# A selective scan whose decays move from two PSUM banks to four places in SBUF

## The diff under test

The decays stand in an SBUF tile with four places of 512 elements in place of two banks of PSUM. ScalarE waits for the recurrence four before, not two, and its program issues the decays four ahead of the recurrences. The VectorE memset of the first column of each sequence covers four places in place of two. The freed PSUM banks are not used for anything else.

```diff
-            AB, Y, TP, SLOTS = PS[:, 0:2], PS[:, 2:2 + NCH], PS[:, 6:8], 2
+            Y, TP, SLOTS = PS[:, 2:2 + NCH], PS[:, 6:8], 2
+            AHEAD = 4
+            AB = st.sb("AB", [P, AHEAD, G4])
...
-                        if n >= 2:
-                            act.wait_ge(h_ready, n - 1)
-                        act.activation(later(AB[:, n % 2, :]), later(tokens(E, c, g)), ACT.Exp, scale=AA[:, 2 * c, s:s + 1]).then_inc(decay_ready, 1)
+                        if n >= AHEAD:
+                            act.wait_ge(h_ready, n - AHEAD + 1)
+                        act.activation(later(AB[:, n % AHEAD, :]), later(tokens(E, c, g)), ACT.Exp, scale=AA[:, 2 * c, s:s + 1]).then_inc(decay_ready, 1)
...
-                    for n in range(NCH + 2):
+                    for n in range(NCH + AHEAD):
                         decay(n)
...
-                            if NCH * r + c + 2 < NCH * NROW:
-                                decay(NCH * r + c + 2)
+                            if NCH * r + c + AHEAD < NCH * NROW:
+                                decay(NCH * r + c + AHEAD)
...
-                    v.memset(AB.rearrange("p a (b t) -> p a b t", t=S)[:, :, :, 0:1], 0.0).then_inc(zeroed, 1)
+                    v.memset(AB[:].rearrange("p a (b t) -> p a b t", t=S)[:, :, :, 0:1], 0.0).then_inc(zeroed, 1)
...
-                            v.tensor_tensor_scan(H[:, r % 2, c], AB[:, n % 2, :], BU[:, r % 2, c], 0.0, ALU.mult, ALU.add).then_inc(h_ready, 1)
+                            v.tensor_tensor_scan(H[:, r % 2, c], AB[:, n % AHEAD, :], BU[:, r % 2, c], 0.0, ALU.mult, ALU.add).then_inc(h_ready, 1)
```

## The computation

```python
xz = x @ in_proj_w.T
u, z = xz[..., :di], xz[..., di:]
u = causal_conv4(u, conv_w, conv_b) * silu(z)
proj = u @ x_proj_w.T
delta, Bm, Cm = proj[..., :1], proj[..., 1:1 + ds], proj[..., 1 + ds:]
delta = softplus(delta @ dt_proj_w.T + dt_proj_b)
A = -exp(A_log)

def step(h, inp):
    ut, dt, Bt, Ct = inp
    dte = exp(dt)
    A_bar = exp(A[None] * dte[..., None])
    h = A_bar * h + Bt[:, None, :] * dte[..., None] * ut[..., None]
    yt = einsum('bis,bs->bi', h, Ct) + D * ut
    return h, yt
...
return y @ out_proj_w.T
```

## Where the time went without the edit

| | us |
|---|---|
| median of 3 runs | 2334.37 |
| the profiled execution, its own time | 2329.63 |
| its span in the profile | 2327.8 |
| VectorE busy, 97.0 to 425.8 us (328.8 us) | 315.00 |
| ScalarE busy, same stretch | 306.72 |
| GpSimd busy, same stretch | 302.94 |
| TensorE busy, same stretch | 262.91 |

### One profiled run, no edit

How to read it: one execution, slowest core, us unless ns; L and a number is a source line. 1 busy time by engine, 2 the same in 40 slices (tenths; PEclk the granted TensorE clock), 3 DMA queues, 4 the chain that set the end, 5 groups by cost and what they waited for, 6 DMA issues and landing times. The chain is left out here.

```text
span 2327.8 us, 35042 instructions
## 1 busy us (share of the span) xinstructions
PE 2069.5 (89%) x12818; PEld 1514.5 (65%) x12818; DVE 1569.7 (67%) x4095; ACT 1002.6 (43%) x2185; POOL 913.1 (39%) x561
## 2 busy tenths in 40 slices
PE   8778887899988897898996888899898899999996
PEld 3377776734664897565473444448556788888886
DVE  6899999624755112565039994706688988888886
ACT  2489999515945420555316873231102221222110
POOL 1599999103715974252004664404111111110010
PEclk9899999999998999999997989999999999999998
DMA  3221111000016575201000001010300000000001
GB/s 118 54 72 58 51 55 55 1 12 1 1 31 229 201 242 178 86 2 50 12 9 35 1 1 43 28 54 1 145 1 3 1 1 1 1 1 1 1 1 37
DMA packets 63518, 109.41 MB, mean 47 GB/s; under 512 B 12530, under 2 KB 44146, under 8 KB 61620
## 3 DMA queue, kind: packets, MB, share of 16 engines
q1 hardware_dynamic: 61812, 102.99, 13.3%
q0 software_dynamic: 1536, 4.20, 0.6%
HBM read 94.19 MB, written 12.98 MB: 46 GB/s over the span
## 5 line engine op out<-in xcount | busy, mean ns | idle before, releaser
L655 POOL TENSOR_TENSOR XT<-scan_DU,scan_BS 128x1024 f32<-128x1024 f32 x128 | 301.7, 2382 | 29.5 <-DVE scan_BUF L841 18.3
L841 DVE TENSOR_TENSOR_SCAN scan_BUF<-scan_PS,XT 128x512 f32<-128x512 f32 x256 | 302.6, 1220 | 12.0 <-POOL XT L655 5.8
L3223 PE MATMUL ex_HP<-XT,pe_DOWN 128*128 128x256 f32 x1024 | 247.3, 388 | 6.0 <-PEq L2959 5.2
L3284 ACT ACTIVATE ex_GH<-ex_HP 128x512 f32<-128x512 f32 x128 | 76.4, 598 | 379.4 <-PE ex_HP L3223 344.7
L3254 PE MATMUL ex_OP<-pe_UP,ex_GH 128*128 128x256 f32 x1024 | 232.4, 381 | 0.0
L693 PE MATMUL scan_PS<-ident,scan_BUF 128*128 128x128 f32 x1024 | 168.2, 289 | 55.5 <-DVE scan_BUF L841 49.4
L3223 PEld LDWEIGHTS ex_HP<-XT,pe_DOWN 128*128 128x128 f32 x1024 | 192.6, 193 | 30.7 <-issue 5.4
L3254 PEld LDWEIGHTS ex_OP<-pe_UP,ex_GH 128*128 128x128 f32 x1024 | 195.1, 191 | 26.1
L752 ACT ACTIVATE scan_PS<-scan_E,scan_AA 128x510 f32<-128x510 f32 x256 | 199.9, 781 | 25.0 <-DVE scan_BUF L841 17.7
L760 ACT ACTIVATE scan_BC<-scan_PS,scan_CT 128x512 f32<-128x512 f32 x256 | 198.2, 776 | 5.7 <-PE scan_PS L693 5.6
L3310 POOL TENSOR_TENSOR ex_AS<-ex_AS,pe_IV 128x512 f16<-128x512 f16 x32 | 53.0, 1682 | 361.8 <-DVE ex_AS L3358 361.8
(11 more groups left out here) (446 smaller groups left out, 4377.1 us busy)
## 6 DMA issues: line engine op xcount, KB each, us to landing
moe_W<-in_L_ffn_w SPq DMA_DIRECT2D x32, 1024.0 KB, 7.5
scan_BS<-mamba_rows SPq DMA_DIRECT2D x64, 256.0 KB, 3.2
pe_DOWN<-in_L_ffn_down SPq DMA_DIRECT2D x1, 4096.0 KB, 12.7
pe_UP<-in_L_ffn_up SPq DMA_DIRECT2D x1, 4096.0 KB, 22.6
moe_dispatch<-moe_BOTH SPq DMA_DIRECT2D x1, 2560.0 KB, 14.5
experts_XE<-moe_dispatch SPq DMA_DIRECT2D x16, 160.0 KB, 2.3
moe_answers<-experts_YE SPq DMA_DIRECT2D x16, 160.0 KB, 3.7
XT<-in_xT SPq DMA_DIRECT2D x4, 512.0 KB, 5.7
```

The lines of the kernel that those rows point to most:

```text
L655: pool.tensor_tensor(BU[:, r % 2, cs], tokens(DU, cs, r // DS), row, ALU.mult).then_inc(bu_ready, 1)
L841: v.tensor_tensor_scan(H[:, r % 2, c], AB[:, n % 2, :], BU[:, r % 2, c], 0.0, ALU.mult, ALU.add).then_inc(h_ready, 1)
L3223: ins = pe.matmul(HP[:, n % 2, a, :], DOWN[:, k, 2 * q + a, :], XT[:, k, b * BLK:(b + 1) * BLK], start=(k == 0), stop=(k == KD - 1))
```

## On the chip

Slower: a run takes 9.6% more time than it did.

The kernel became slower: 2560.91 us, median of 4 runs (2556.4 to 2563.74), against 2334.7 us for the kernel before (4 runs, 2330.88 to 2335.52). The ratio is 1.0957, with a 95% interval of [1.0911, 1.1003]. The predicted time was 2588 us, in a range of 2530 to 2630.

What follows compares the result with a forecast made beforehand. VectorE and GpSimd, both nearly full in the scan stage, were to take turns: 304 us of GpSimd, 270 of recurrences and 8 of handovers make 582 in place of 329, 253 more, giving 2588 us, range 2530 to 2630.

Steps and rivals of the forecast that it cites:

- More places can give back about 5 us at best: Scan stage, decay ring: VectorE idled 12.0 us before recurrences, 5.8 because of GpSimd, so extra places return about 5 us.
- Such a pair takes turns: Scan stage: a VectorE instruction with two SBUF operands works only after GpSimd's product; L800 took up to 2824 ns against 683.
- The alternative: Scan stage: slower-reading recurrences leave GpSimd unhindered, only ScalarE waits go, about 2328 us; chances: faster 0.07, within 0.2% 0.06.
- The stage becomes a sum: Scan stage: GpSimd's 304 us, recurrences' 270 and about 8 for handovers add to 582 us in place of 329.
- what a recurrence costs, and the handovers: Scan stage: 0.93 us between two products, 1.18 where rows hold GpSimd up, half each: 270 us, plus about 8 for handovers.
- Nothing after it overlaps this: After the scan stage: no later work hides the stage's added 253 us.

## Looking back

### Why the prediction was right, and where its sum was off

The main cause, shown: with the decays in SBUF a recurrence reads both operands from SBUF, and then it and GpSimd's product, which reads SBUF too, take turns in place of running side by side. With one operand in SBUF and the other taken from PSUM, and nothing else changed, the kernel took 2328.72 us; with both in SBUF, 2560.91 us. With both in SBUF but GpSimd's products cut down to two elements each it took 2324.46 us, so it needs GpSimd's reads as well. By the change recurrences went from a mean of 1.22 us to 2.16, products from 2.38 to 3.12, and the stage's last recurrence started 230.2 us later, which is the whole loss.

This is what the Trainium skill's page "SBUF — State Buffer", section "Who interferes with whom", states: a VectorE instruction with two SBUF inputs contends with a GpSimd instruction that reads SBUF, not with one that only writes it. The traces agree on both halves: products beside such recurrences took 3.12 us on average in place of 2.38, while memsets of 1024 elements beside them stayed at 952 ns.

Point by point:

- **"More places can give back about 5 us at best."** No run goes against it, and none shows that they give back anything. The bound rested on the idle time of VectorE before recurrences (12.0 us, 5.8 of it GpSimd's doing), not on the 17.7 us that ScalarE waited. With two places in SBUF in place of four the loss stayed (2566.14 us against 2560.91, intervals overlapping). With four places and the recurrence's other operand in PSUM the last recurrence started 5.6 us sooner, but VectorE had not waited less before recurrences (17.5 us); the recurrences themselves were busy for 291.8 us in place of 302.6.
- **"Such a pair takes turns."** Held, though it was carried over to 256 recurrences from a single pair of another operation. That operation, L800, reads two SBUF operands too: its median is 683 ns, and the one issued beside a product took 1.90 us and ended 0.55 us after that product, while a recurrence with its PSUM operand ran at 1.22 us through the same product. The alternative, that a recurrence at 1.2 us for 512 elements leaves GpSimd room, would have given 2328 us, and did not happen.
- **"The stage becomes a sum."** Held in form: GpSimd's 304 us plus the recurrences. This sum came out too large by 23 us. The forecast for the stage was 582 us, and the recurrences start at 96.8 us and end at about 656, which is 559.
- **The step that was mis-sized: what a recurrence costs, and the handovers.** The forecast had 0.93 us for half of the recurrences, 1.18 for the other half, 270 us in all, and 8 us for handovers: 278. Measured: 559 - 304 = 255 us, or 1.00 us for each of the 256, with handovers and VectorE's few other operations in it; the steady cycle says nearly the same, (4.35 - 2.37) / 2 = 0.99. So the pair of recurrences in a cycle cost 1.98 us and not 2.11, and no 8 us of handovers stand beside it. One cycle of the kernel after shows where the rest is hidden:

```profile
399.19 1.19 DVE L843 TENSOR_TENSOR_SCAN scan_BUF<-scan_AB,XT 128x512 f32<-128x512 f32 x1
399.34 3.20 POOL L657 TENSOR_TENSOR XT<-scan_DU,scan_BS 128x1024 f32<-128x1024 f32 x1 [2.28 <-DVE scan_BUF L843]
400.30 3.32 DVE L843 TENSOR_TENSOR_SCAN scan_BUF<-scan_AB,XT 128x512 f32<-128x512 f32 x1
403.55 1.19 DVE L843 TENSOR_TENSOR_SCAN scan_BUF<-scan_AB,XT 128x512 f32<-128x512 f32 x1
```

  The product ends (at 402.54) 2.16 us after the recurrence that it waited for, where it takes 2.37 undisturbed; the recurrence that waited for the product ends 1.08 us after it, and the next one 1.12 us later. That makes 4.36 us, the cycle to within 0.01. So each instruction overlaps the one before it by 0.1 to 0.2 us. The forecast had taken 0.25 off the recurrence between two products and nothing off the other, for which it had 1.18 us (302.6 / 256, of the kernel before) where this cycle shows 1.12.
- **"Nothing after it overlaps this."** Held: the stage lost 230.2 us and the span 229.9.

TensorE's granted clock in the stage fell from 0.94 to 0.78 of full speed on average, that is a mix of its levels of 1.2 and 2.4 GHz, and the transposes went from a mean of 289 to 352 ns. TensorE's transposes stood idle for 206.0 us behind recurrences, so this cost the kernel nothing that can be seen. With the recurrence's other operand in PSUM the clock in the stage was 0.95, so its fall came with the turns and was not what slowed the stage.

### What to carry to other kernels

Before a VectorE operand moves from PSUM to SBUF, ask where its other operand lies and what GpSimd does meanwhile. If both would lie in SBUF and GpSimd reads SBUF at the same time, add the two engines' times up, as here, where the stage went from 329 to 559 us; if GpSimd only writes, or one operand stays in PSUM, they run side by side. A deeper ring is worth what the busiest engine waits for its producer, not what the producer waits for its consumer: here at most the 5.2 us for which ScalarE's decays held recurrences up, and no run shows that four places gained any of it, against 230 us lost by the place.

### What the runs showed of the hardware

Time spent waiting for a turn stands in the profile as busy time, on both engines. VectorE's share rose from 67% to 71% of a longer span with the same work, and a page read by busy shares alone would call for less VectorE work. Minimum, median and maximum of one line are the sign: 1190/1217/3372 ns for the same shape.

A product may wait for more than one recurrence, and starting first does not spare it. In the kernel after, at the start of the stage, four products in a row took 17.60 us, the first of them 9.298 us, beside six recurrences back to back that all started after it:

```profile
99.25 17.60 POOL L657 TENSOR_TENSOR XT<-scan_DU,scan_BS 128x1024 f32<-128x1024 f32 x4 [5.14 <-DVE scan_BUF L843]
99.60 6.79 DVE L843 TENSOR_TENSOR_SCAN scan_BUF<-scan_AB,XT 128x512 f32<-128x512 f32 x6
```

The product's start stands 0.35 us ahead of the first recurrence's, and it ended at 108.54, 2.15 us after the sixth recurrence, as a product does in the steady part after the one that it waited for. With GpSimd's products cut down to two elements each, the start of the stage shows the same order: the first of four two-element instructions took 7.128 us, where 0.19 us is its time alone, and ended with the sixth recurrence:

```profile
101.98 7.56 POOL L660 TENSOR_TENSOR XT<-scan_DU,scan_BS 128x2 f32<-128x2 f32 x4 [5.15 <-DVE scan_BUF L846]
102.34 6.79 DVE L846 TENSOR_TENSOR_SCAN scan_BUF<-scan_AB,XT 128x512 f32<-128x512 f32 x6
```

In the steady part a product waits for one recurrence only (a median of 3.12 us in place of 2.37). What decides whether VectorE keeps its turn for six instructions or for one was not tried.
